# FFN units moved between head groups, ring rows paced, key heads turned ahead of query heads: a decoder layer on eight cores

## The chip, the cores and the metric

The kernel runs as one program on 8 cores of one Trainium2 chip, without exchange between the cores: core c computes tokens 128c to 128c+127 of 1024. The metric is the device time in microseconds of the slowest core; the numbers of separate runs are given with their median. Core 0 is the slowest in the profile and is the core that the rows below show, unless they name another.

## What is computed

One decoder layer on x (16 x 64 tokens of 512): causal grouped-query attention with rotary positions, in which every query head also attends to a second, latent set of keys and values; a linear cross attention to a context; and an FFN whose weights and activations pass through a quantize and dequantize step in blocks of 16. Cut to what matters:

```python
q, k, v = x @ w_q, x @ w_k, x @ w_v            # 32 query heads, 8 key heads of 128
lk, lv = (x @ w_lq) @ w_lk, x @ w_lv           # 32 latent heads
q, k, lk = rope(q), rope(k), rope(lk)
attn = causal_attn(q, repeat(k, 4), repeat(v, 4)); lat = causal_attn(q, lk, lv)
x = x + attn @ w_o + lat @ w_lo
x = x + xattn(layernorm(x), ctx)
Wg, Wu, Wd = int4_block_qdq of w_gate, w_up, w_down       # per row, blocks of 16 inputs
h = silu(A @ Wg.T * g) * (A @ Wu.T * g)                   # A: x in fp8 blocks
x = x + quant_act(h) @ Wd.T * gm
```

The FFN weights do not depend on x, so the kernel quantizes them on each core while the attention runs.

## The kernel before, in words

**The eight groups.** The attention is done in eight passes of `for g in range(KVH)`, one key head with its four query heads and four latent heads each; the text calls them the first to the eighth (last) group. On TensorE (PE) a group is: the score products (`Ssc`, after the mask's matmul at line 1391), the second half of the next group's query projection, the output projection of the group before in two calls of four heads, the key and value projection, the transposes of the probabilities (line 1420), the latent value projection, the attention-value products (`AV_full`, line 1437), the latent key projection (`lk`, line 1283), two half output projections, `turn_heads(g + 1)`, which transposes the nine roped heads of the next group into PSUM, and half of the query projection after that. DVE multiplies the projections by cosine and sine (lines 845 to 848), POOL adds the two products (`add_rope`, line 556), and TensorE waits for that in `turn_heads`. ACT then copies the turned heads out of PSUM, keys first and queries second, and the scores wait for both (`kT_rdy`, `qT_rdy`).

**The FFN units.** Between these steps stand 68 units of FFN weight work. A *turn* brings one tile of weights to the layout in which blocks of 16 lie along the free axis: TensorE transposes four 128 x 128 pieces into a PSUM bank, DVE takes block maxima and multiplies by their reciprocals (lines 869 to 875), ACT rounds in two steps (lines 664 and 666), POOL multiplies the scales back (`product`, line 564). Gate and up tiles (22 turns, the letter t) are then stored to DRAM by a DMA that ACT issues in `store_rows`, where it first waits for POOL's product; they come back later through gathers by index into a ring of 8 slots in SBUF (`fill_ring`, on POOL). The 12 down units (d) read their weights from the same ring and are not stored. A *back* turn (b for down, a for gate and up rows) transposes the quantized tile again; ACT copies a high half in fp16, DVE subtracts it to get the low half. The transposes of successive units use two PSUM banks, UB0 and UB1, in turn, so TensorE may start a unit only when DVE has read the unit two before it.

**What sets the order.** Nothing is scheduled by a program: every engine runs its own instructions in the order written, and waits on semaphores at the head of its queue. The sequence of units is the string `SCHEDULE`; where they stand is the table `PER_PLACE`, ten places for each of the eight groups, with the number of units at each place. On TensorE place 0 follows the second query half, place 1 the first output projection, place 2 lies inside the latent value projection, place 3 ahead of the attention-value products, place 4 ahead of lk, places 5, 6 and 7 around the two half output projections, place 8 behind `turn_heads`, place 9 ahead of the scores. In the last group, units of places 2 to 9 are taken two at a time, ahead of each single head of the last output projection. On ACT, the units of places 0 to 3 come behind the copies of the transposed probabilities, place 4 behind the copies of the attention-value products, places 5 to 7 **ahead of the key copies**, places 8 and 9 behind them. On DVE, places 0 and 1 come behind the softmax, the short rope behind place 1, the long rope of the latent keys behind place 4. On POOL, the rope additions stand ahead of the units of places 0, 3 and 5, and a unit's product, and a ring fill if the table `FILLS` has one, at the unit itself or the next.

Of the kernel before, what the change touches and what calls it, by code (L numbers as in the profile page):

```python
# [17 lines left out]
P = 128  # L18
# [6 lines left out]
GROUP = HEADS // KVH  # L25
HK = 2 * GROUP
# [137 lines left out]
def down_unit(c, o):  # L164
# [5 lines left out]
assert [u for kind, u in USES if kind == "turn"] == list(range(len(UNITS)))  # L170

PLACES = 10
PER_PLACE = ([0, 0, 0, 0, 0, 1, 0, 1, 1, 1] + [1, 1, 0, 1, 1, 1, 0, 1, 1, 1] * 4 + [1] * (2 * PLACES) +
             [1, 1, 0, 2, 2, 2, 1, 1, 1, 1])
assert sum(PER_PLACE) == len(SCHEDULE.replace(" ", ""))


# [47 lines left out]
def backs_before(v):  # L225
    return len([1 for k, _ in USES[:v] if k != "turn"])
# [49 lines left out]
class Memory:  # L276
# [122 lines left out]
    "const_ld x_ld ctx_ld ck_ld first_ld firstk_ld lq_ld cw_ld cq_ld ri_ld idx_ld w_ld0 w_ld1 wo_ld0 wo_ld1 wo_ld2 "  # L399
    "dve_own pool_own var_rdy root_rdy xn_rdy xT_full xT_rdy lq_full lq_rdy "  # L400
    "cT_full cT_rdy U_full U_rdy k_full kneg k_exp eT_full eT_rdy eT_rdy1 G_full GT_rdy M_full MT_rdy "
    "q_full kv_full lv_full lk_full rope_in roped v_rdy T_full qT_rdy kT_rdy mask_rdy S_full shifted exp_done "
    "p_rdy PT_full pT_rdy AV_full aT_rdy o_done zeroed "
    "wg_ld0 wg_ld1 turned ratio raised rounded quant stored0 stored1 stored2 stored3 stored4 "
    "back u_hi u_lo "
# [19 lines left out]
def layer_pass(nc, mem, dram, sem, sweep):  # L425

    s = sem
# [5 lines left out]
    M, D = mem, dram  # L433
    ident = M.ident
# [31 lines left out]
    with nc.Block() as block:  # L466
# [47 lines left out]
        def _(pool):  # L514
# [52 lines left out]
            def fill_ring(q):  # L567
                kind, r = RING_ITEMS[q]
                if q >= RING:
                    freed, count = ring_freed(q - RING)  # L570
                    pool.wait_ge(s[freed], count)
                if kind == "rows":
                    for place in range(UNIT_SLOTS):
                        pool.wait_ge(stored[place], stores_to(place, last_row_unit(r // FT)))
                if kind == "down":
                    n = rows_of(r)
                    gather(M.ring[0:n, q % RING, :], D["w_downT"], M.idx_mid[0:n, r:r + 1])\
                        .then_inc(ring_ld[q % RING], 16)
                else:
                    m, i = divmod(r, FT)  # L580
                    n = rows_of(i)
                    gather(M.ring[0:n, q % RING, :], D["scratch"][m], M.idx_mid[0:n, i:i + 1])\
                        .then_inc(ring_ld[q % RING], 16)

            def at_use(v):

                kind, u = USES[v]
                if v and rows_turn(v - 1):
                    product(USES[v - 1][1])
                if kind == "turn" and UNITS[u][0] == "down":  # L590
                    product(u)
                for q in FILLS[v]:
                    fill_ring(q)

            for r in range(3):
# [47 lines left out]
        def _(act):  # L643
# [41 lines left out]
                copy(M.vals[:, g % 2, to], src).then_inc(s["v_rdy"], 1)  # L685

            def keys(g):
                act.wait_ge(s["T_full"], g + 1)
                copy(M.keys[:, 0, :], M.S[:, 0:P])
                copy(M.keys[:, 1:, :], TB1).then_inc(s["kT_rdy"], 1)  # L690

# [106 lines left out]
            for n, c in enumerate(ORDER[:-1]):  # L798
                act.wait_ge(s["hT_full"], n + 1)
                for i0, i1, rows in tile_parts(c):  # L800
                    ins = copy(M.hT[0:rows, 0, i0:i1, :], HB[n][0:rows, i0 - 4 * c:i1 - 4 * c, :])
# [374 lines left out]
        def _(pe):  # L1176
            T = nc.tensor
# [108 lines left out]
            def turn_heads(g):  # L1286
                pe.wait_ge(s["roped"], 3 * g + 3)
                if g:
                    pe.wait_ge(s["aT_rdy"], 2 * g)
                    pe.wait_ge(s["shifted"], g)  # L1290
                else:
                    pe.wait_ge(s["eT_rdy"], KT - 1)
                    pe.wait_ge(s["eT_rdy1"], KT - 1)
                    pe.wait_ge(s["cT_rdy"], 1)
                T.transpose(M.S[:, 0:P], M.roped[:, HK * P:], ident)
                for a in range(HK):
                    ins = T.transpose(M.TB[:, a, :], M.roped[:, a * P:(a + 1) * P], ident)
                ins.then_inc(s["T_full"], 1)

# [446 lines left out]
```

## Time and profile before

| | us |
|---|---|
| median of 3 runs | 345.87 (345.37 to 346.69) |
| the profiled execution, device time | 347.45 |
| its span on core 0, first to last instruction | 345.8 |
| spans of cores 0 to 7 | 345.8, 339.3, 343.4, 334.9, 339.7, 336.3, 341.2, 336.0 |
| busy on core 0: PE, DVE, ACT, POOL | 303.9 (88%), 211.0 (61%), 137.9 (40%), 123.1 (36%) |
| heads of the 4th, 5th, 6th, 7th, 8th group turned from | 124.7, 152.6, 178.8, 206.4, 234.4 |
| end of the last output projection | about 268 |

Everything after 268 us (cross attention and the FFN itself) is the same in both kernels. The eight groups before it are a chain in which TensorE hardly rests, so a time is read there as the sum of TensorE's steps plus the waits in brackets: in a timeline a row's bracket gives the idle time ahead of it and the engine or DMA that ended it.

### The profile page before, as it was taken

The numbers are of one execution on the slowest core, as the hardware profiler recorded it, in microseconds if no ns is written. First come the engines' busy times: TensorE is split into PE (matmuls) and PEld (weight loads), VectorE is DVE, ScalarE is ACT, GpSimd is POOL, SyncE is SP. The second block draws the span as 40 slices with busy tenths as digits, with TensorE's granted clock in tenths as the row PEclk, the third lists the DMA queues.
The fourth block names the chain that finished last, engine by engine and source line by source line (L and its number), as shares of the span: only waits on it lengthen the run. The fifth ranks groups of instructions, "written<-read, shape, count | busy, mean of one in ns | idle before, by whom it ended". The sixth has DMA issues, their size and how long they took to land. (4 is left out here: it accounts for less than half of the span.)

```text
span 345.8 us, 4726 instructions; the slowest of 8 cores (334.9 to 345.8 us)
## 1 busy us (share of the span) xinstructions
PE 303.9 (88%) x1676; PEld 176.5 (51%) x1682; DVE 211.0 (61%) x486; ACT 137.9 (40%) x299; POOL 123.1 (36%) x127
## 2 busy tenths in 40 slices
PE   0999994999887969999998998999789799999974
PEld 0364563656444544764764664666354346644431
DVE  2552424995736859587586467562345885596893
ACT  3642231625623532454545454353245496003210
POOL 2115251334725573253274235357220148200240
PEclk9999998799998989999999999999899999999999
DMA  7998999703999499179369554637710000000001
GB/s 200 301 338 312 320 314 345 263 36 112 286 313 352 134 303 384 70 220 351 160 195 333 240 189 167 247 76 263 255 53 2 31 1 2 0 2 0 0 0 38
DMA packets 14269, 62.32 MB, mean 180 GB/s; under 512 B 1856, under 2 KB 2384, under 8 KB 11296
## 3 DMA queue, kind: packets, MB, share of 16 engines
q1 hardware_dynamic: 7072, 41.70, 36.0%
q0 software_dynamic: 3776, 14.11, 12.3%
q10 hardware_dynamic: 3392, 6.16, 4.9%
q8 instruction: 14, 0.23, 0.3%
q14 instruction: 15, 0.12, 0.1%
HBM read 56.06 MB, written 5.90 MB: 179 GB/s over the span
## 5 line engine op out<-in xcount | busy, mean ns | idle before, releaser
L1249 PE MATMUL PJ<-qkv_room,xT 128*128 128x512 f32 (+1 forms) x192 | 79.1, 549 | 0.0
L564 POOL TENSOR_TENSOR unit<-unit,u_scale 128x512 f32<-128x512 f32 (+2 forms) x34 | 35.9, 1056 | 69.2 <-ACT unit L666 69.0
L1305 PE MATMUL O<-wo,early 128*128 128x512 f32 x128 | 59.0, 595 | 1.2 <-ACT early L645 1.2
L1249 PEld LDWEIGHTS PJ<-qkv_room,xT 128*128 128x128 f32 x192 | 35.3, 198 | 25.5 <-issue 22.7
L556 POOL TENSOR_TENSOR roped<-rope 128x512 f32<-128x512 f32 (+1 forms) x24 | 24.0, 1000 | 59.0 <-DVE rope L848 58.9
L664 ACT ACTIVATE unit<-unit 128x512 f32<-128x512 f32 (+2 forms) x34 | 20.9, 614 | 53.3 <-DVE unit L875 53.1
L869 DVE TENSOR_REDUCE u_rec<-UB 128x32 f32<-128x512 f32 (+2 forms) x34 | 22.5, 663 | 19.5 <-DMA scratch<-unit 6.3
L1305 PEld LDWEIGHTS O<-wo,early 128*128 128x128 f32 x128 | 22.5, 190 | 21.3 <-issue 19.3
L518 POOL DMA_INDIRECT ring<-scratch,bits x22 | 21.4, 971 | 14.9 <-PE UB L1232 9.1
L881 DVE TENSOR_TENSOR wd_room<-UB,wd_room 128x512 f16<-128x512 f32 (+2 forms) x16 | 8.0, 521 | 30.0 <-ACT wd_room L645 30.0
L881 DVE TENSOR_TENSOR w_room<-UB,w_room 128x512 f16<-128x512 f32 (+1 forms) x22 | 14.3, 676 | 19.1 <-ACT w_room L645 19.1
L645 ACT ACTIVATE early<-TB 64x512 f32<-64x512 f32 (+1 forms) x32 | 18.1, 593 | 14.4 <-PE TB L1420 10.5
L875 DVE TENSOR_TENSOR unit<-UB,u_rec 128x512 f32<-128x512 f32 (+2 forms) x34 | 22.8, 671 | 1.2
L666 ACT ACTIVATE unit<-unit 128x512 f32<-128x512 f32 (+2 forms) x34 | 20.9, 614 | 1.1
L845 DVE TENSOR_TENSOR rope<-PJ,const 128x512 f32<-128x512 f32 (+1 forms) x24 | 13.2, 549 | 11.9 <-PE PJ L1283 8.8
L645 ACT ACTIVATE w_room<-UB 128x512 f16<-128x512 f32 (+2 forms) x23 | 13.0, 589 | 18.0 <-PE UB L1232 10.8
L1209 PE MATMUL UB<-const,w_room 128*128 128x128 f32 (+1 forms) x88 | 14.5, 294 | 6.5 <-DMA w_room<-w_gate,bits 4.6
L645 ACT ACTIVATE vals<-PJ 128x128 f32<-128x128 f32 (+1 forms) x16 | 6.9, 433 | 32.6 <-PE PJ L1249 32.6
L1209 PEld LDWEIGHTS UB<-const,w_room 128*128 128x128 f32 (+1 forms) x88 | 11.6, 151 | 14.3 <-issue 11.3
L620 POOL TENSOR_TENSOR qkv_room<-qkv_room,vals 128x512 f32<-128x512 f32 x7 | 7.3, 1044 | 24.6 <-DVE vals L1001 24.6
L1437 PEld LDWEIGHTS TB<-early,vals 128*128 128x128 f32 x128 | 15.3, 194 | 1.2 <-issue 1.1
L1437 PE MATMUL TB<-early,vals 128*128 128x128 f32 x128 | 15.9, 277 | 0.0
(247 smaller groups left out, 519.8 us busy)
## 6 DMA issues: line engine op xcount, KB each, us to landing
qkv_room<-w_qkv SPq DMA_DIRECT2D x7, 2560.0 KB, 14.1
wo<-w_o SPq DMA_DIRECT2D x16, 1024.0 KB, 18.8
scratch<-unit ACTq DMA_DIRECT2D x20, 256.0 KB, 7.4
wlk<-w_lk SPq DMA_DIRECT2D x8, 256.0 KB, 15.6
qkv_room<-w_qkv SPq DMA_DIRECT2D x1, 1536.0 KB, 15.1
qkv_room<-w_qkv SPq DMA_DIRECT2D x1, 1024.0 KB
scratch<-unit ACTq DMA_DIRECT2D x2, 192.0 KB, 9.8
ring<-scratch,bits POOLq DMA_INDIRECT x22, 6.1
```

The lines of the kernel that those rows point to most:

```text
L518: return pool.indirect_dma_start(out=out, out_offset=None, in_=table, in_offset=bass.IndirectOffsetOnAxis(ap=idx, axis=0))
L556: nc.gpsimd.tensor_tensor(M.roped[:, lo:lo + w], M.rope1[:, src], M.rope2[:, src], ALU.add).then_inc(s["roped"], 1)
L564: nc.gpsimd.tensor_tensor(unit, unit, spread(M.u_scale[0:n, u % UNIT_SLOTS, 0:w // BLK], w // BLK), ALU.mult)\
L645: return nc.scalar.activation(dst, src, ACT.Copy, scale=scale)
L664: nc.scalar.activation(unit, unit, ACT.Copy, scale=WS, bias=ROUND).then_inc(s["raised"], 1)
L869: own.link(V.tensor_reduce(rec, bank, AX.X, ALU.max, apply_absolute_value=True))
L875: V.tensor_tensor(blocks(unit_of(M, u)[0:n, 0:w]), bank, spread(rec, nb), ALU.mult)\
L881: ins = V.tensor_tensor(lo, bank, hi, ALU.subtract)
L1209: ins = T.transpose(bank[0:n, k, :], M.wraw[:, m, k, i * P:i * P + n], ident)
L1249: ins = T.matmul(out, lhs[:, k, :], rhs[:, k, :], start=(k == 0), stop=(k == KT - 1))
L1305: ins = T.matmul(M.O[:, :], M.aT[:, g % 2, kind * GROUP + h, :], M.wo[:, q % WO_SLOTS, h, :], start=(q + h == 0), stop=(q == 2 * KVH - 1 a ...
L1437: ins = T.matmul(M.TB[:, kind * GROUP + h, :], M.vals[:, g % 2, lo:lo + HD], M.pT[:, 2 * h + kind, :], start=True, stop=True)
```

## The change

Three things. (1) `PER_PLACE` gets a new table: the third, fourth and fifth group have nine units instead of eight (one more at place 6), the last has nine instead of twelve; the sequence of units is the same, so from the third group's place 6 on every unit stands one to three places earlier than before. (2) On POOL every ring fill from the third back turn on first waits until the back turn two before it is done. (3) `turn_heads` transposes the latent keys' heads (`range(GROUP, HK)`) ahead of the query heads and signals them by their own semaphore, `K_full`, for which ACT's key copies wait; the queries' copies still wait for all.

```diff
-PER_PLACE = ([0, 0, 0, 0, 0, 1, 0, 1, 1, 1] + [1, 1, 0, 1, 1, 1, 0, 1, 1, 1] * 4 + [1] * (2 * PLACES) +
-             [1, 1, 0, 2, 2, 2, 1, 1, 1, 1])
+PER_PLACE = ([0, 0, 0, 0, 0, 1, 0, 1, 1, 1] + [1, 1, 0, 1, 1, 1, 0, 1, 1, 1] + [1, 1, 0, 1, 1, 1, 1, 1, 1, 1] * 3 + [1] * (2 * PLACES) +
+             [1, 1, 0, 2, 1, 1, 1, 1, 1, 0])
...
                 for q in FILLS[v]:
+                    if backs_before(v) > 2:
+                        pool.wait_ge(s["back"], backs_before(v) - 2)
                     fill_ring(q)
...
             def keys(g):
-                act.wait_ge(s["T_full"], g + 1)
+                act.wait_ge(s["K_full"], g + 1)
...
                 T.transpose(M.S[:, 0:P], M.roped[:, HK * P:], ident)
-                for a in range(HK):
+                for a in range(GROUP, HK):
+                    ins = T.transpose(M.TB[:, a, :], M.roped[:, a * P:(a + 1) * P], ident)
+                ins.then_inc(s["K_full"], 1)
+                for a in range(GROUP):
                     ins = T.transpose(M.TB[:, a, :], M.roped[:, a * P:(a + 1) * P], ident)
                 ins.then_inc(s["T_full"], 1)
```

ACT's queue at the end of the third group, before. `unit 96x512` is the rounding of gate tile 10 (the last, 96 rows), `wd_room` the copy of a back turn, `scratch` a store, `keys` and `qT` the copies of the turned heads:

```order
L655 DMA scratch<-unit 128x512 [waits quant]
L664 ACTIVATE unit<-unit 96x512 [waits ratio]
L666 ACTIVATE unit<-unit 96x512 [waits raised]
L645 ACTIVATE keys<-S 128x128 [waits T_full]
L645 ACTIVATE keys<-TB 128x512
L645 ACTIVATE qT<-TB 128x512 [waits T_full]
L645 ACTIVATE wd_room<-UB 128x4x128 [waits back]
L655 DMA scratch<-unit 96x512 [waits quant]
```

The same queue now (line numbers are two higher):

```order
L657 DMA scratch<-unit 128x512 [waits quant]
L666 ACTIVATE unit<-unit 96x512 [waits ratio]
L668 ACTIVATE unit<-unit 96x512 [waits raised]
L647 ACTIVATE wd_room<-UB 128x4x128 [waits back]
L657 DMA scratch<-unit 96x512 [waits quant]
L647 ACTIVATE keys<-S 128x128 [waits K_full]
L647 ACTIVATE keys<-TB 128x512
L647 ACTIVATE qT<-TB 128x512 [waits T_full]
```

The copy of the back turn and the store of gate tile 10 have moved ahead of the key copies.

TensorE at the same place, before. `L1209 ... w_room` is the turn of an up tile, `L1225` a back turn, `L1218` a down turn out of the ring, `roped` the heads, `S` the scores, `L1249` the query halves, `L1305` the output projection:

```order
L1297 MATMUL TB<-const,roped 128x128 x8
L1225 MATMUL UB<-const,unit 128x128 x4
L1249 MATMUL PJ<-qkv_room,xT 128x512 x2
L1209 MATMUL UB<-const,w_room 128x128 x4
L1391 MATMUL S<-mask,ident 128x512
L1395 MATMUL S<-keys,qT 64x128 x8
L1249 MATMUL PJ<-qkv_room,xT 128x512 x2
L1218 MATMUL UB<-const,ring 128x128 x4
L1305 MATMUL O<-wo,early 128x512 x4
```

And now:

```order
L1227 MATMUL UB<-const,unit 128x128 x4
L1297 MATMUL S<-const,roped 128x128
L1299 MATMUL TB<-const,roped 128x128 x4
L1302 MATMUL TB<-const,roped 128x128 x4
L1211 MATMUL UB<-const,w_room 128x128 x4
L1251 MATMUL PJ<-qkv_room,xT 128x512 x2
L1220 MATMUL UB<-const,ring 128x128 x4
L1396 MATMUL S<-mask,ident 128x512
L1400 MATMUL S<-keys,qT 64x128 x8
L1251 MATMUL PJ<-qkv_room,xT 128x512 x2
```

The back turn stands ahead of the heads, the up tile ahead of the query half, and the down turn has moved from behind the scores to ahead of them.

TensorE in the last group, before, from the attention-value products on (`L1232` are back turns of rows out of the ring, `L1305` single heads of the output projection):

```order
L1437 MATMUL TB<-early,vals 128x128 x8
L1232 MATMUL UB<-const,ring 128x128 x8
L1305 MATMUL O<-wo,early 128x512
L1232 MATMUL UB<-const,ring 128x128 x8
L1305 MATMUL O<-wo,early 128x512
L1232 MATMUL UB<-const,ring 128x128 x8
L1305 MATMUL O<-wo,early 128x512
L1232 MATMUL UB<-const,ring 128x128 x8
L1305 MATMUL O<-wo,early 128x512
L1232 MATMUL UB<-const,ring 128x128 x4
L1232 MATMUL UB<-const,ring 128x96 x4
L1305 MATMUL O<-wo,early 128x512 x3
```

And now, its end:

```order
L1305 MATMUL O<-wo,early 128x512
L1234 MATMUL UB<-const,ring 128x128 x8
L1305 MATMUL O<-wo,early 128x512
L1234 MATMUL UB<-const,ring 128x96 x4
L1305 MATMUL O<-wo,early 128x512 x4
```

Five pairs of units have become three pairs and one unit; four heads follow in a row instead of three.

## Rows read from the trace of the kernel before

**Rows 1.** Timeline, PE: start, length (us), engine, line, tiles, count, [idle before <-releaser].

```profile
34.66 0.39 PE L1391 MATMUL S<-mask,ident 128*128 128x512 bf16 x1 [0.86 <-ACT keys L645]
...
58.82 1.94 PE L1209 MATMUL UB<-const,w_room 128*128 128x128 f32 x8 [4.55 <-DMA w_room<-w_gate,bits]
```

**Rows 2.** The same, end of the third and start of the fourth group.

```profile
124.68 0.33 PE L1295 MATMUL S<-const,roped 128*128 128x128 f32 x1 [2.87 <-POOL roped L556]
...
134.01 0.63 PE L1218 MATMUL UB<-const,ring 128*128 128x128 f32 x4 [0.69 <-DMA ring<-w_downT,bits]
```

**Rows 3.** Timeline, ACT, the same stretch: gate tile 10's rounding, then the keys.

```profile
126.92 0.63 ACT L664 ACTIVATE unit<-unit 96x512 f32<-96x512 f32 x1 [5.24 <-DVE unit L875]
...
128.12 0.26 ACT L645 ACTIVATE keys<-S 128x128 f32<-128x128 f32 x1
128.28 0.58 ACT L645 ACTIVATE keys<-TB 128x512 f32<-128x512 f32 x1
```

**Rows 4.** Timeline, POOL, the same stretch: a ring fill, the last rope, the product.

```profile
121.13 0.95 POOL L518 DMA_INDIRECT ring<-w_downT,bits  x1 [0.30 <-issue]
...
123.34 1.28 POOL L556 TENSOR_TENSOR roped<-rope 128x512 f32<-128x512 f32 x1
...
128.29 1.06 POOL L564 TENSOR_TENSOR unit<-unit,u_scale 96x512 f32<-96x512 f32 x1 [1.55 <-ACT unit L666]
```

**Rows 5.** Timeline of core 3, POOL: the same ring fill there.

```profile
111.71 0.95 POOL L518 DMA_INDIRECT ring<-w_downT,bits  x1 [0.27 <-issue]
```

**Rows 6.** Timeline of core 3, PE: the down turn that reads it.

```profile
122.77 0.60 PE L1218 MATMUL UB<-const,ring 128*128 128x128 f32 x4
```

**Rows 7.** Timeline, PE, core 0: fourth group from place 4, and the fifth's scores.

```profile
147.01 0.60 PE L1209 MATMUL UB<-const,w_room 128*128 128x128 f32 x4
147.44 1.02 PE L1283 MATMUL PJ<-wlk,lqT 128*128 128x512 f32 x2
...
152.61 0.27 PE L1295 MATMUL S<-const,roped 128*128 128x128 f32 x1
...
154.03 1.88 PE L1249 MATMUL PJ<-qkv_room,xT 128*128 128x512 f32 x4
...
156.97 0.39 PE L1391 MATMUL S<-mask,ident 128*128 128x512 bf16 x1 [0.62 <-ACT keys L645]
...
158.48 1.98 PE L1249 MATMUL PJ<-qkv_room,xT 128*128 128x512 f32 x4
...
183.62 0.39 PE L1391 MATMUL S<-mask,ident 128*128 128x512 bf16 x1 [1.25 <-ACT keys L645]
```

**Rows 8.** Timeline, DVE, fourth group: a turn, the long rope, a low part.

```profile
147.64 0.69 DVE L869 TENSOR_REDUCE u_rec<-UB 128x32 f32<-128x512 f32 x1
...
149.68 0.68 DVE L845 TENSOR_TENSOR rope<-PJ,const 128x512 f32<-128x512 f32 x1
150.28 0.75 DVE L848 TENSOR_TENSOR rope<-PJ,const 128x256 f32<-128x256 f32 x2
152.22 0.69 DVE L881 TENSOR_TENSOR wd_room<-UB,wd_room 128x512 f16<-128x512 f32 x1 [1.19 <-ACT wd_room L645]
```

**Rows 9.** Timeline, ACT: a rounding, the copies behind it, the fifth group's last rounding.

```profile
147.63 0.63 ACT L664 ACTIVATE unit<-unit 128x512 f32<-128x512 f32 x1 [2.56 <-DVE unit L875]
...
148.95 1.08 ACT L645 ACTIVATE early<-TB 128x512 f32<-128x512 f32 x2
...
181.62 0.63 ACT L664 ACTIVATE unit<-unit 128x512 f32<-128x512 f32 x1 [1.00 <-DVE unit L875]
```

**Rows 10.** Timeline, PE, last group: a pair of units and a head.

```profile
258.87 1.25 PE L1232 MATMUL UB<-const,ring 128*128 128x128 f32 x8
259.95 1.02 PE L1305 MATMUL O<-wo,early 128*128 128x512 f32 x2
```

**Rows 11.** Windows: us, PE, PEld, DVE, ACT, POOL busy, PEclk, DMA share, GB/s.

```profile
117.00:134.00 17.00, 13.25 (x59) 7.35 (x59) 12.49 (x24) 8.55 (x17) 8.24 (x8) 0.90 0.89 291
```

**Rows 12.** Timeline, DVE, last group: the scores' row maxima.

```profile
243.79 0.69 DVE L937 TENSOR_REDUCE bits<-S 128x8 f32<-128x512 f32 x1 [4.25 <-remote]
```

More of the change, by code:

```diff
@@ L401 @@
     "cT_full cT_rdy U_full U_rdy k_full kneg k_exp eT_full eT_rdy eT_rdy1 G_full GT_rdy M_full MT_rdy "
-    "q_full kv_full lv_full lk_full rope_in roped v_rdy T_full qT_rdy kT_rdy mask_rdy S_full shifted exp_done "
+    "q_full kv_full lv_full lk_full rope_in roped v_rdy K_full T_full qT_rdy kT_rdy mask_rdy S_full shifted exp_done "
     "p_rdy PT_full pT_rdy AV_full aT_rdy o_done zeroed "
```

## The prediction

> **What bounds the kernel now.** The page's table of engines comes first: TensorE is busy for most of the span and every other engine for less than two thirds, so the span is TensorE's own work plus what it waits for. The timeline of PE, read for its waits alone, then shows three kinds of them. TensorE waits for a DMA early (4.55 us at 58.82) [rows 1]; at the end of the third group it waits 2.87 us for the turned (roped) heads and, soon after, 0.69 us for ring rows [rows 2]; and at most score products it waits some tenths to 1.25 us for the keys [rows 1, 7]. The last thing to see is who is late there. On ACT the key copies begin when the rounding of the unit ahead of them ends, not when the heads have been turned: rounding starts at 126.92 [rows 3] and takes 1.32 for its two steps (147.63 to 148.95) [rows 9], and the keys start at 128.12 [rows 3]. So what the third to sixth group lose is set by the chain TensorE, DVE, ACT, POOL of one FFN unit, and by what stands ahead of the keys in ACT's queue. That queue is what the change rewrites.
>
> I count on core 0, the slowest, in its own profiled execution (347.45 us, of which 345.8 are the span); the median of the runs shown, 345.87, lies 1.6 us lower, and I add the sum to the median.
>
> **Parts that cost or give nothing.** *Pacing.* The new wait on POOL asks for the back turn that lies two back turns behind the place in hand. Where that is more than the fill asked for already (ring rows 0 to 8), POOL has just passed a product of a turn that TensorE issues after that back turn; from row 9 on it asks for the same or less. So it never holds. What is left are 22 added instructions on an engine that is idle most of the time: 0. *Keys first.* In the first group ACT is free, so the 0.86 us wait [rows 1] falls by half of the heads' turning, 0.98 (152.61 to 154.03 less a unit of 0.43) [rows 7], that is by some 0.45. On core 0 this is lost again in the 4.55 us for the gathered rows at 58.82 [rows 1], which land when they land. I take 0; at best it is -0.4. In the later groups the keys wait for ACT's queue, and turning them first gives nothing.
>
> **Third group.** The moved unit is gate tile 10, from place 7 to place 6; the back turn behind it goes ahead of the heads, up tile 0 to place 8, and the first down turn of the second chunk from the next group's place 0 to place 9, ahead of the scores. The heads don't move: POOL ends the last rope at 123.34 + 1.28 = 124.62 [rows 4], with the same queue ahead of it, and TensorE starts at 124.68 [rows 2]. So the extra unit hides in the 2.87 us. Behind the heads it turns. Gate tile 10 still gets its ratio when DVE reaches it, for rounding at 126.92, done by 128.2. Now the back turn's copy stands next (0.6, to 128.7), then gate tile 10's store, which waits for POOL's product, 128.29 + 1.06 = 129.35 [rows 4], and about 0.4 for its issue. The keys start at 129.75 instead of 128.12, 1.6 later, and are ready 0.74 after that (128.28 + 0.58 - 128.12) [rows 3], at 130.5. And the down turn now stands ahead of the scores. It needs the ring piece that POOL issued at 121.13 [rows 4]; it waited for it until 134.01 [rows 2], so this landed at about 133.95, and POOL's order up to that issue is unchanged. So: down turn at 134.0, scores from 134.45 to 135.8 (1.51 before, 156.97 to 158.48 [rows 7], less some 0.2 of waiting for the queries), the second half of the next queries 1.8, one unit 0.43: the output projection starts at 138.05. Before it was 134.01 + 0.46 = 134.47. **+3.6**, of which 0.43 is work. Two bounds. Core 3 issued its piece at 111.71 and did that turn at 122.77 without a wait [rows 5, 6]: if core 0's landed in time, only the keys' 1.6 would stay. And after the 4.55 us of rest eight transposes took 1.94 us [rows 1], where the nine of the heads take 0.98: a rest of 3.4 ahead of the down turn can bring the slower pace again, up to +2.5 more. I take the middle one, since it is this core's own landing.
>
> The Trainium skill, "DMA: Bandwidth & Descriptors", section "Queues, rings and completion order", says that each DMA engine goes round robin between the queues that have work, a packet at a time. Three queues were at work here, at 291 GB/s from 117 to 134 [rows 11]. By that rule this piece and the one ahead of it, 0.52 MB, would take some 5.4 us at a third of the rate and land near 126.5, before the down turn asks for it, and the sum would be that of rival B. The trace disagrees, with 12.8 us from issue to landing, and I go by the trace.
>
> **Fourth group**, counted from the end of the attention-value products (0 = 147.01 before) [rows 7]. Before, it took 11.5 us from there to the end of the scores (158.48), with five units and some 0.8 of waits; a sixth unit of 0.43 (147.01 to 147.44) makes 11.1 of work. TensorE wants place 7 at 5.6 (152.61 - 147.01). Now place 4 is a back turn, and DVE must wait for ACT's copy of it, as at 152.22 [rows 8]. ACT: rounding of place 3 until 1.65, two copies of 1.08 [rows 9] until 2.7, the back turn's copy until 3.25. DVE: low part 0.65 until 3.9, rope 1.3 (149.68 to 150.28 + 0.75) until 5.2, turn at place 5, 2.0 (147.64 to 149.68) [rows 8], until 7.2, turn at place 6 until 9.15. Place 7 needs the PSUM bank of place 5: TensorE gets it at 7.25. Heads until 8.7; place 8 needs place 6's bank and ends at 9.6; half the queries until 11.35; place 9 needs place 7's low part, and ACT copies that only behind the rounding of place 6 (10.4) and a store (10.8): copy 11.25, low part 11.95, unit until 12.4. Keys until 12.0, queries 12.5, scores end at 13.75 instead of 11.5. **+2.3**, bounds 0.43 (the unit alone) and 2.7.
>
> **Fifth group**, counted from the end of the scores (158.48 before). Place 0 is a back turn now, and its copy stands behind ACT's copies of the probabilities, so DVE gets past it at 11.55, past the turn of place 1 at 13.6, a short rope 14.2, the turns of places 3 and 4 at 17.75, the long rope 19.0, the back turn of place 5 at 21.3 (ACT is there at 20.6), and the turns of places 6 and 7 at 22.85 and 24.85. Before, place 7's rounding began at 181.62 [rows 9], that is at 23.1. The keys follow it in both. **+1.8**, bounds 0.43 and 2.2.
>
> **Sixth and seventh group**: ten units as before, in another mix. By the same steps the sixth ends as it did (+0.1). In the seventh a back turn at place 0 makes place 2 wait 0.9 for its bank. **+1.0**, bounds 0 and 1.5.
>
> **Last group.** Three units fewer. A pair of units and one head of the output projection take 259.95 + 1.02 - 258.87 = 2.1 there [rows 10], a head alone 0.9. Before, the last two pairs and the head between them took 3.05; now one unit and a head take 1.5: **-1.55**.
>
> **Sum**: 3.6 + 2.3 + 1.8 + 1.0 - 1.55 = 7.15; 345.87 + 7.15 = **353.0 us**. The low ends (1.6, 0.43, 0.43, 0, -1.55, -0.4) add to +0.5, the high ends to about +11.
>
> **Rivals.** *A, faster.* TensorE's own work decides: keys and banks are ready when it asks. The place is ACT's queue ahead of the keys in groups three to six: if the copies begin within 0.3 us of the keys' own turning there, the waits of 0.62 and 1.25 [rows 7], each with some 0.2 for the queries, go, for 0.43 of work each; third group 0, last -1.55. That is -0.4 - 1.0 - 1.55 = -2.95: 342.9. For it: in the third group a unit does hide in the 2.87. Against it: rows 3, where the keys follow the rounding. 0.14.
> *B, slower by less.* The ring piece is there in time, as on core 3: the third group costs 1.6, the sum is +5.15, 351.0. 0.15.
> *C, about the same.* The fourth to seventh group cost near their low ends, because DVE and ACT catch up where I have them wait, and the third its 1.6: +1.0, 346.9. 0.10.
> *D, slower, less a chance event.* In the last group DVE of core 0 got the scores' signal 4.25 us late [rows 12], and TensorE paid 2 us or more; nothing in the change touches it. If it is absent afterwards, 350. 0.05.
>
> **How the numbers follow.** Forecast 0.56, A 0.14, B 0.15, C 0.10, D 0.05. The forecast by itself runs from 350.5 to 356. The range reaches down to 345.5, which leaves out A, and up to 356.5, which leaves out some 0.04. A difference under 0.5% (344.1 to 347.6) is about what a measurement of this kernel can't tell from none: faster 0.14, same 0.10, slower 0.76.
>
> **What would show it.** In the PE timeline of the changed kernel: ahead of the score products at the end of the third group a wait of 3 us or more for a ring DMA (none: B); key copies on ACT of core 0 some 5 us after the heads start, behind a store; in the fourth group waits of the transposes of places 7 and 8 for DVE, together 2 us; in the fifth a wait for keys of 1.5 or more; in the last group four lone heads behind the last unit. The forecast is wrong if the wait for keys is gone in the fourth and fifth group, or if the three moved units show no wait for a bank.

## The result: slower by 3.55%, beyond the forecast's range

The changed kernel takes **358.3 us** (median of 357.34, 359.38 and 358.32) where the kernel before takes 345.6. The ratio, taken of the means of all comparable runs with the profiled execution of the kernel before among them, is 1.0355, 95% interval 1.031 to 1.040, or +12.3 us. The forecast was 353.0, the range 345.5 to 356.5: the sign is right, the size is not. Runs in which one die (cores 0 to 3 or 4 to 7) ran at a lower clock and over 1% longer are left out of all comparisons; where few are left, no interval stands.

The profiled execution (357.34 us) has another slowest core. Core 0, on which the forecast was counted, is now the fastest:

```profile
core 0: 339.2 us, clock 0.992
core 1: 348.4 us, clock 0.980
...
core 3: 351.3 us, clock 0.977
core 4: 355.9 us, clock 0.976
...
core 6: 355.3 us, clock 0.981
```

To see where the time went, each core's span is cut at the rows in which the heads of a group are turned (`S<-const,roped`), and at the first transposes of the cross attention (`TB<-const,qkv_room`). Differences of their start times, in us:

| stretch | before, 8 cores | changed, 8 cores | before, core 0 | changed, core 4 |
|---|---|---|---|---|
| 4th to 5th heads | 26.1 to 28.9 | 31.05 to 38.0 | 27.9 | 37.1 |
| 5th to 6th | 26.16 | 27.1 (die 0), 28.0 (die 1) | 26.16 | 28.0 |
| 6th to 7th | 27.65 | 28.1 | 27.65 | 28.1 |
| 7th to 8th | 28.01 | 29.07 | 28.0 | 29.1 |
| 8th to cross attention | 42.4 to 42.8 (die 0), 38.66 (die 1) | 36.95 (die 0; core 3 37.1), 41.8 to 43.7 (die 1) | 42.4 | 41.9 |

The last two columns differ by 9.1 + 1.8 + 0.45 + 1.05 - 0.5, less 1.9 since core 4 reaches its fourth heads at 122.76 and core 0 did at 124.68: +10.0, against 10.1 between the two spans. Nearly all is lost between the fourth and the fifth heads.

The timeline of TensorE (PE) on the changed kernel's core 4 shows the place, as [rows 2] did before (start, length, engine, line, tiles, count, [idle before]):

```profile
122.76 0.33 PE L1297 MATMUL S<-const,roped 128*128 128x128 f32 x1 [1.47 <-POOL roped L556]
...
131.85 1.09 PE L1220 MATMUL UB<-const,ring 128*128 128x128 f32 x4 [4.45 <-DMA ring<-w_downT,bits]
132.73 0.63 PE L1396 MATMUL S<-mask,ident 128*128 128x512 bf16 x1
133.30 1.97 PE L1400 MATMUL S<-keys,qT 128*64 128x128 f32 x16
135.20 2.95 PE L1251 MATMUL PJ<-qkv_room,xT 128*128 128x512 f32 x4
...
138.43 3.60 PE L1310 MATMUL O<-wo,early 128*128 128x512 f32 x8
```

TensorE rests 4.45 us for the ring rows, with the scores queued behind that turn, and then works slowly: the scores take 1.97 where 1.09 is usual. The windows of the same core (PE, PEld, DVE, ACT, POOL busy, granted clock, DMA share, GB/s) give the granted clock as 0.50, the lower of the two levels, 1.2 GHz, after the 4.45 us of rest:

```profile
131.80:136.80 5.00, 4.95 (x23) 3.26 (x24) 3.30 (x6) 1.29 (x3) 0.59 (x2) 0.50 1.04 400
```

Core 1 rested 2.71 us there, and its clock stayed up:

```profile
130.88 0.63 PE L1220 MATMUL UB<-const,ring 128*128 128x128 f32 x4 [2.71 <-DMA ring<-w_downT,bits]
...
134.93 2.31 PE L1310 MATMUL O<-wo,early 128*128 128x512 f32 x5
```

So from this turn to the output projection it is 4.05 us on core 1 (cores 2 and 6 alike; core 6 rested 3.19), 5.6 on core 3, which rested 6.4, and 6.6 on core 4. Why the longer rest cost less is in the windows of half a microsecond. On both cores the granted clock falls to 0.50 soon after 130 us, within the rest, and is up again soon after 136.5. Core 4's rest ended at 131.85, so it worked through some 5.3 us of that stretch, core 3's at 133.61, so it worked through 3.3. At half speed that loses about 2.7 and 1.65 us; measured are 2.5 and 1.6. Cores 0, 5 and 7 did not wait for the ring.

Core 6 is only 0.6 us shorter than core 4 and had no such loss: its third group costs 2.8 us more than core 0's did before, and its part after the start of the cross attention, the same in both kernels, takes 71.5 us (68.8 to 71.5 over the cores, 69.0 on core 4). So the clock alone does not make this execution slow; several cores are late, each for its own sum of reasons.

In the fourth group, core 4 again, against [rows 7], two turns wait for DVE:

```profile
150.96 0.60 PE L1227 MATMUL UB<-const,unit 128*128 128x128 f32 x4
...
155.47 0.66 PE L1220 MATMUL UB<-const,ring 128*128 128x128 f32 x4 [0.89 <-DVE wd_room L883]
155.96 1.88 PE L1310 MATMUL O<-wo,early 128*128 128x512 f32 x4
159.33 0.66 PE L1227 MATMUL UB<-const,unit 128*128 128x128 f32 x4 [1.49 <-DVE unit L877]
159.82 0.27 PE L1297 MATMUL S<-const,roped 128*128 128x128 f32 x1
```

And what [rows 12] showed on die 0, the late signal to DVE in the last group, is now on die 1, on all four of its cores. Here DVE and POOL of core 4:

```profile
255.67 0.69 DVE L939 TENSOR_REDUCE bits<-S 128x8 f32<-128x512 f32 x1 [5.59 <-remote]
```

```profile
253.08 0.95 POOL L518 DMA_INDIRECT ring<-scratch,bits  x1 [0.30 <-issue]
```

The scores had ended at 249.9. POOL was in the middle of eight ring fills, one every 1.25 us, of which that row is the last; DVE went on 1.6 us after its end, 5.8 us after the scores. Three questions follow: does the ring's landing make the loss at the fourth heads, do the bank waits make the rest, and what has the late signal to do with it?

### The profile page after: what moved, and what is told of

Read it like the earlier page. It is cut to its first block and busy times, and to the rows that moved or that the text cites. A ratio compares the mean times of both kernels' runs of the same rounds, so it can differ in the third digit from the quotient of the medians.

```text
span 355.9 us, 4732 instructions; the slowest of 8 cores (339.2 to 355.9 us)
## 1 busy us (share of the span) xinstructions
PE 306.4 (86%) x1682; PEld 176.0 (49%) x1682; DVE 211.2 (59%) x486; ACT 138.4 (39%) x299; POOL 122.8 (34%) x127
## 3 DMA queue, kind: packets, MB, share of 16 engines
q0 software_dynamic: 3776, 14.11, 12.3%
## 5 line engine op out<-in xcount | busy, mean ns | idle before, releaser
L1251 PE MATMUL PJ<-qkv_room,xT 128*128 128x512 f32 (+1 forms) x192 | 77.8, 542 | 0.0
L883 DVE TENSOR_TENSOR wd_room<-UB,wd_room 128x512 f16<-128x512 f32 (+2 forms) x16 | 8.0, 521 | 29.8 <-ACT wd_room L647 28.7
L647 ACT ACTIVATE w_room<-UB 128x512 f16<-128x512 f32 (+2 forms) x23 | 13.1, 589 | 16.7 <-PE UB L1234 12.3
L1211 PEld LDWEIGHTS UB<-const,w_room 128*128 128x128 f32 (+1 forms) x88 | 10.5, 143 | 14.9 <-issue 8.5
L1442 PE MATMUL TB<-early,vals 128*128 128x128 f32 x128 | 15.7, 276 | 0.0
## 6 DMA issues: line engine op xcount, KB each, us to landing
scratch<-unit ACTq DMA_DIRECT2D x20, 256.0 KB, 10.1
```

Of the source, the lines that this page charges most:

```text
L647: return nc.scalar.activation(dst, src, ACT.Copy, scale=scale)
L883: ins = V.tensor_tensor(lo, bank, hi, ALU.subtract)
L1211: ins = T.transpose(bank[0:n, k, :], M.wraw[:, m, k, i * P:i * P + n], ident)
L1251: ins = T.matmul(out, lhs[:, k, :], rhs[:, k, :], start=(k == 0), stop=(k == KT - 1))
L1442: ins = T.matmul(M.TB[:, kind * GROUP + h, :], M.vals[:, g % 2, lo:lo + HD], M.pT[:, 2 * h + kind, :], start=True, stop=True)
```

## Experiments

**The two small edits alone.** The old table; pacing and keys first stay.

```diff
-[1, 1, 0, 1, 1, 1, 1, 1, 1, 1] * 3 + [1] * (2 * PLACES) +
-[1, 1, 0, 2, 1, 1, 1, 1, 1, 0]
+[1, 1, 0, 1, 1, 1, 0, 1, 1, 1] * 3 + [1] * (2 * PLACES) +
+[1, 1, 0, 2, 2, 2, 1, 1, 1, 1]
```

> The old table of places with the two small edits of the change: ring fills paced, key heads turned first. Theory 1 (the table makes the whole loss, the small edits cost nothing): within 0.5% of the kernel before, 344.5 to 347.5 us; the first group's wait for keys falls by about 0.45, later ones stay. Theory 2 (pacing holds ring fills back, so that rows come late): slower by 2 us or more, with POOL waiting for a back turn ahead of its ring fills. Theory 3 (keys first pays in every group): faster by 1 to 3 us, the waits for keys of groups three to six under 0.3 us.

Measured: 1.0005 (0.997 to 1.004). The wait for keys of the first group falls from 0.86 to 0.42; the later ones stay (0.62 and 1.24 in the fourth and fifth group, as in [rows 7]). Theory 1: the two small edits by themselves cost nothing, and the loss comes in with the table.

**One unit put back** behind the scores: the rows of the third and fourth group.

```diff
-[1, 1, 0, 1, 1, 1, 1, 1, 1, 1] +
-[1, 1, 0, 1, 1, 1, 1, 1, 1, 1] +
+[1, 1, 0, 1, 1, 1, 1, 1, 1, 0] +
+[2, 1, 0, 1, 1, 1, 1, 1, 1, 1] +
```

> The changed kernel with one unit put back: the down turn of the third group's place 9, which stands ahead of the scores, goes to place 0 of the fourth group, behind the second query half, where it was. Theory 1 (on the cores whose ring rows land late, TensorE rests ahead of this turn with the scores queued behind it, and then runs at the lower clock): the time from the fourth heads to the fifth falls by 4 to 6 us on the late cores, and the kernel takes 352 to 355 us instead of 358.9. Theory 2 (the loss of the third to fifth group is the chain of DVE and ACT behind nine units, wherever the ninth stands): the wait moves to the next place, and the kernel stays at 357 us or more.

Measured: 354.4 us, ratio 1.020 (1.013 to 1.028). On cores 2 to 7 (cores 0 and 1 have a granted clock of 0.91 in this profile) the fourth to the fifth heads take 32.5 to 32.6, the one that waits for the ring too (0.66 us, on core 3). So the scatter of 31 to 38 us is gone with the down turn that stood ahead of the scores: theory 1 for the late cores. But theory 2 has a share: the lowest value is 1.5 above the changed kernel's 31.05, since with two units at place 0 the turn of place 1 waits 1.1 for DVE on most cores.

**Ring pieces issued earlier.**

```diff
-                    if g == 2 and place in (0, 1, 3, 4):
-                        fill_ring(KT + (0, 1, 3, 4).index(place))
+                    if g == 2 and place in (0, 1):
+                        for i in range(2):
+                            fill_ring(KT + 2 * place + i)
```

> The changed kernel with the four ring pieces of the second down chunk issued by POOL at places 0 and 1 of the third group, two at each, instead of 0, 1, 3 and 4; so the last one is issued some 8 to 10 us earlier, ahead of SP's loads of that group. Theory 1 (the landing of that last piece, slowed by SP's loads, is what the down turn waits for): no core waits for the ring in the third group, the keys' lateness of 1.6 us is left there, and the kernel takes 351 to 354 us. Theory 2 (transfers of all cores share what the memory gives, so an earlier issue only delays other rows): a wait of the same size stays at the ring, or comes up at the rows of w_up or w_o, and the kernel takes 356 us or more.

Measured: 354.6 us, 1.018 (1.012 to 1.025), half a microsecond above theory 1's range. No core waits for the ring in the third group, and the fourth to the fifth heads take 31.05 or 31.06 on all eight. Core 5 (PE):

```profile
129.53 0.66 PE L1221 MATMUL UB<-const,ring 128*128 128x128 f32 x4 [0.16 <-DVE wd_room L884]
130.63 0.39 PE L1397 MATMUL S<-mask,ident 128*128 128x512 bf16 x1 [0.45 <-ACT keys L648]
...
134.40 3.60 PE L1311 MATMUL O<-wo,early 128*128 128x512 f32 x8
```

POOL issued the last of the four pieces there at 113.63, ahead of SP's 2.5 MB load of projection weights at 117.98, and on the eight cores this piece landed 4.4 to 6.4 us after its issue; in the changed kernel it was issued 2.9 to 3.8 us behind that load on every core, and took 8.0 to 14.4 on the seven cores with a landing on record. So some 6 us of the loss (1.0355 less 1.018; with both intervals 3 to 9) are the landing and the rest it brings. What is left, 31.05 against 26.14, is no matter of the ring.

**Nine units in the fifth group alone**, eleven in the last: the rows of the third, fourth and last group.

```diff
-[1, 1, 0, 1, 1, 1, 1, 1, 1, 1] +
-[1, 1, 0, 1, 1, 1, 1, 1, 1, 1] +
...
-[1, 1, 0, 2, 1, 1, 1, 1, 1, 0]
+[1, 1, 0, 1, 1, 1, 0, 1, 1, 1] +
+[1, 1, 0, 1, 1, 1, 0, 1, 1, 1] +
...
+[1, 1, 0, 2, 2, 2, 1, 1, 1, 0]
```

> The kernel before with keys first and pacing, and of the table one step alone: nine units in the fifth group, eleven in the last (its place 9 empty), third and fourth group as before. Theory 1 (a ninth unit costs what its bank waits and its own 0.43 us are; in the fifth about 1 to 1.8, with 0.5 to 1.5 in the sixth and seventh, less about 0.5 in the last): 346.5 to 348.5 us. Theory 2 (every ninth unit costs a third of the whole loss of 13 us): 349.5 us or more.

Measured: 354.6 us, a single run without an interval (the profile is of an execution of 355.0), which by its number is theory 2, and a miss for mine. By stretches: on die 0 the fifth to the sixth heads take 27.5, then 29.1 and 28.4, and 38.0 at the least in the last (38.0, 38.0, 39.5, 40.7): +1.35 + 1.45 + 0.4 - 0.6 = +2.6 over the kernel before, near what I had set. On die 1 the last two are 29.8 to 31.6 and 41.0 to 43.6. The slowest core lies on that die; its surplus is not units but late signals, in the seventh group too. The same turn on PE, core 4 and then core 1:

```profile
222.20 1.11 PE L1240 MATMUL UB<-const,ring 128*128 128x128 f32 x4 [2.07 <-DVE wd_room L889]
```

```profile
217.76 0.66 PE L1240 MATMUL UB<-const,ring 128*128 128x128 f32 x4 [0.62 <-DVE wd_room L889]
```

ACT took the turned probabilities 1.2 us after TensorE began them on die 0, 2.6 on die 1.

**Early ring pieces in the kernel before**, by the same four lines.

> The kernel before with the four ring pieces of the second down chunk issued at places 0 and 1 of the third group. Theory 1 (their landing costs the kernel before up to 1.6 us on late cores, where the down turn stands behind the scores): no wait for the ring there, the time from the fourth heads to the fifth is 26.1 to 27.1 us on all cores, and the kernel is 0.5 to 1.5 us faster, 345 to 346.5. Theory 2 (an earlier issue delays the rows of w_up or w_o as much): no gain, or slower by up to 2 us.

Measured: **343.1 us, ratio 0.990 (0.987 to 0.992)**, faster than both kernels. The fourth to the fifth heads take 26.14 on all eight cores (26.1 to 28.9 before): theory 1, with a gain of some 3.6 us that is more than twice what I had named.

**The ninth unit at place 2** instead of 6, early pieces.

```diff
-[1, 1, 0, 1, 1, 1, 1, 1, 1, 1] * 3
+[1, 1, 1, 1, 1, 1, 0, 1, 1, 1] * 3
```

> The changed kernel with early ring pieces, and the ninth unit of the third, fourth and fifth group at place 2 (inside the latent value projection) instead of place 6. Theory 1 (the fourth group loses 3.2 us because the units of places 4 to 7 follow each other faster than DVE works them off, so that places 6 and 7 wait 0.9 and 1.5 us for a bank): with the unit at place 2 these waits are under 1 us together, the time from the fourth heads to the fifth falls from 31.05 to 28 to 29.5 us, from the fifth to the sixth to 26.6 to 27, and the kernel takes 350 to 352 us. Theory 2 (nine units are too many for DVE and ACT in any order): the waits come up at other places, 31 us and 354 us stay.

Measured: 353.7 us, 1.021 (1.014 to 1.028). The fourth to the fifth heads take 27.8 to 28.4 instead of 31.05, with no wait for a bank above 0.45 us left at places 4 to 7: the 3.2 us of the fourth group are the spacing of its units. The fifth group then takes 29.4 on die 1 and 30.4 on die 0, not 26.6 to 27; the heads wait 1.69 for the rope behind DVE's chain, and the turn at place 2 waits 1.66 to 1.75 on die 0 (core 0 below), 0.74 on die 1:

```profile
170.42 0.52 PE L1227 MATMUL UB<-const,ring 128*128 128x128 f32 x3 [1.66 <-DVE wd_room L890]
```

So theory 1 holds in the fourth group and theory 2 in the fifth, and the total is that of the early pieces alone.

**Idle matmuls ahead of the down turn** in the changed kernel.

```diff
+                    if (c, o) == (1, 0):
+                        keep_busy(18, bank.rearrange("p k n -> p (k n)"))
```

> The changed kernel with 18 idle bf16 matmuls of 128x512 (about 0.21 us each, 3.8 us) on TensorE ahead of the down turn that waits for the ring in the third group, so that TensorE doesn't rest there. In the changed kernel the way from this turn's start to the output projection took 4.05 us on cores that rested up to 3.2 us, and 5.6 and 6.6 us, at a granted clock of 0.5, on those that rested 6.4 and 4.5. Theory 1 (the rest brings the lower clock, and that is 1.6 to 2.5 us of the loss on the late cores): this way takes 4.05 us on all cores, those that land late too; cores whose rows land early lose up to 3.8 us, and the slowest core gains 1 to 2.5: 356 to 357.5 us. Theory 2 (what is slow there is the transfers that share the memory with TensorE's operands, not the rest): still 5.6 to 6.6 us on the late cores, and 358 us or more.

Measured: 355.8 and 354.9 us, two runs, where the kernel before takes 346.0 on that chip: some 9.3 us more instead of 12.3. From the down turn's start to the output projection it is 4.02 to 4.06 us on all eight cores. Core 3, which had taken 5.6, and core 4, which had taken 6.6:

```profile
130.53 4.56 PE L1184 MATMUL UB<-idle 128*128 128x512 bf16 x18
134.92 0.60 PE L1222 MATMUL UB<-const,ring 128*128 128x128 f32 x4
...
138.95 3.60 PE L1312 MATMUL O<-wo,early 128*128 128x512 f32 x8
```

```profile
133.34 0.63 PE L1222 MATMUL UB<-const,ring 128*128 128x128 f32 x4 [0.74 <-DMA ring<-w_downT,bits]
...
137.40 3.17 PE L1312 MATMUL O<-wo,early 128*128 128x512 f32 x7
```

On core 4 the rows came 9.6 us after its heads (123.72), as late as in the changed kernel, and with the DMA at 374 GB/s (400 there) the granted clock from 133.3 to 137.4 is 1.00, as it was on core 1 of the changed kernel at 398 (131.8 to 136.8). So it was not the load on memory that slowed TensorE. Theory 1: it is the rest that brings the lower clock, and the clock is worth 1.6 to 2.5 us of the loss on the cores that rest long.

**Holding POOL's burst**, by the same two lines in the kernel before and in the changed one.

```diff
+                    if g + 2 == KVH and place == 7:
+                        pool.wait_ge(s["shifted"], KVH)
```

> The kernel before; POOL waits at place 7 of the seventh group until DVE has taken the last score products, and only then goes on with its burst of ring fills. In every profile so far DVE of the four cores of one die takes these products 4 to 6 us late, and only there. Theory 1 (what is late is the signal, and POOL's burst of six to eight indirect DMAs makes it so): the late signal is gone on both dies, the stretch from the eighth heads to the cross attention falls from 42.5 to 38.7 us there, and the kernel takes 342 to 344 us where the kernel before takes 346 to 347. Theory 2 (the signal is late by itself, whatever POOL does): it stays, and the kernel takes as long as before. Theory 3 (the rows that are held back then come late for the last units): a wait for the ring in the last group, 347 us or more.

> The changed kernel with POOL held as in the run of the kernel before: at place 7 of the seventh group until DVE has taken the last score products. Theory 1 (POOL's burst makes the signal late): the stretch from the eighth heads to the cross attention falls from 42 to 37 us on the die that has the late signal, the kernel takes 352.5 to 354.5 us. Theory 2 (late by itself): 42 us stay there, and 358 us in all.

Measured: 352.1 us, 1.017 (1.010 to 1.024), and 358.2 us, 1.035 (1.029 to 1.041). In the kernel before all three theories miss; in the changed one the number is theory 2's, its mechanism is not. In both the late signal to DVE is gone on all cores, and in its place the next one, to ACT, is late, on the four cores of one die again: by 5.8 to 6.4 us in the kernel before, by 4.4 to 4.8 in the changed one. Kernel before with the hold, core 0, ACT and then POOL:

```profile
251.16 1.21 ACT L647 ACTIVATE early<-TB 64x512 f32<-64x512 f32 x2 [11.12 <-remote]
```

```profile
239.64 0.95 POOL L518 DMA_INDIRECT ring<-scratch,bits  x1 [6.54 <-DVE s_sb L942]
...
248.39 0.95 POOL L518 DMA_INDIRECT ring<-scratch,bits  x1 [0.30 <-issue]
```

TensorE had begun the transposes that ACT waits for at 244.0; usually ACT follows 1.2 us later; the 11.12 in the bracket is all of its idle time. Here it came 1.8 us after the end of POOL's eight fills. On the other die the same hold costs nothing (38.66). The signal follows the burst.

**The burst cut in three**, by two holds between the late signals. In the kernel before with early pieces:

```diff
+                    if g + 2 == KVH and place == 9:
+                        pool.wait_ge(s["shifted"], KVH)
+                    if g + 1 == KVH and place == 3:
+                        pool.wait_ge(s["pT_rdy"], 2 * KVH)
```

> The kernel before with early ring pieces, and POOL's burst of ring fills in the last group cut in three: it waits at place 9 of the seventh group until DVE has taken the last score products, and at place 3 of the last group until ACT has copied the last turned probabilities. In the run with the one hold the late signal moved behind the burst (from DVE's scores to ACT's probabilities, 18.2 us after the heads instead of 12.3). Theory 1 (signals of TensorE come late on one die while POOL issues a burst, so shorter bursts between the signals leave them on time): the stretch from the eighth heads to the cross attention is 38.7 to 39.5 us on all cores, and the kernel takes 339.5 to 341.5 us, where early pieces alone take 343.1. Theory 2 (they come late there whatever the burst's length): 41 us or more stay on one die, and 343 us or more.

Measured: 342.9 us, 0.993 (0.989 to 0.996), no gain over the early pieces alone (0.990). The stretch is 38.67 on die 0 and 39.5 to 40.5 on die 1, between the two theories. The last part of the cut burst still has five fills, and on die 1 ACT takes the turns among them some 0.6 to 1.9 us late. The slowest core is another one there, so the total doesn't show it.

The changed kernel with both (holds at places 8 and 1):

> The changed kernel with early ring pieces and with POOL's burst of the last group cut in three (holds at place 8 of the seventh and place 1 of the last group). Theory 1 (early pieces take the ring wait out, the cut takes most of the late signal out; what is left is the table's own cost): the stretch from the eighth heads to the cross attention is 37 to 38.5 us on all cores, the sum over the kernel before with the same two edits (342.9 us) is +1.7 for the keys and +3.2 for the bank waits and the unit (fourth heads to fifth, 26.1 to 31.05), +0.95 to 1.9, +0.45 and +1.05 in the next three, -1.7 in the last: 348.5 to 350 us, still slower than the kernel before. Theory 2 (the loss of the slowest core has another cause that the stretches of the profile don't show): 353 us or more.

Measured: 352.5 us where the kernel before took 349.5 on that chip, 1.0085 (1.004 to 1.013). The eighth heads to the cross attention take 36.9 to 37.1 us on all eight cores. On core 2, of the die that had the late signal of the fifth group in this run (28.0 to 28.1 from the fifth to the sixth heads), DVE takes the scores as soon as they are there:

```profile
249.51 0.69 DVE L944 TENSOR_REDUCE bits<-S 128x8 f32<-128x512 f32 x1
```

The number lies between those of the two theories, on a chip on which the kernel before is slower too. Against the kernel before with both edits it is 1.0085 / 0.9926 = 1.016, with both intervals some 1.010 to 1.022, or 3.5 to 7.7 us; the holds stand at other places there and the chips differ. The lowest values of the stretches give 4.9 + 0.95 + 0.45 + 1.05 - 1.7 = 5.65. So the table's own cost, waits for banks above all, is some 5.5 us, and the other 7 of the 12.3 are landing, clock and late signals that the changed kernel has over the one before. With early pieces alone the two kernels differ by 1.018 / 0.990 = 1.029, or 10 us: the early pieces gave the changed kernel 6 and the kernel before 3.6. So of the 7 some 2 go with the landing and the clock and 4 to 5 with the cut burst, each known to 2 or 3 us only.

## Why the prediction missed, step by step

**Pacing and keys first: 0.** Right. Of the keys, the 0.44 us of the first group are gained and not seen in the total, as said.

**Third group: +3.6. This is the step that failed**: the 2.5 us for the clock behind the rest were left out of its sum, and it measured +5.9 on the slowest core. The mechanism is the forecast's: the down turn ahead of the scores waits for the ring, the keys come 1.6 later. On core 0 of the changed kernel ACT's key copies start 5.08 us after its heads (118.09), behind the store's wait, as written down:

```profile
122.80 0.33 ACTq L657 DMA_DIRECT2D scratch<-unit  x1
123.17 0.28 ACT L647 ACTIVATE keys<-S 128x128 f32<-128x128 f32 x1 [1.06 <-POOL unit L564]
```

Without a ring wait the output projection starts 9.67 after the heads, on cores 0 and 7, where it was 8.0 at the least: 1.67, the forecast's low end. On core 4 the rows came 9.1 us after its heads (131.85 less 122.76), where I had 9.3: landing and wait are the forecast's there. What failed is the pace behind the wait. I had named "up to +2.5 more" as a bound and left it out; from the down turn to the output projection core 4 takes 6.6 us, not 4.05, at a granted clock of 0.50, and its output projection starts 15.7 after its heads against 9.8 for core 0 before: +5.9.

The fault behind it is "I take the middle one, since it is this core's own landing": one core in one execution was counted, while the time is that of the slowest of eight. Core 0's own landing came early in the changed kernel. Which core is late changes with the run, and core 6 comes within 0.6 us of core 4 with 2.8 in this step and no loss of clock.

How the miss of 5.3 us adds up: on core 4 the third group is 2.3 above the forecast, the fourth 0.9, the fifth 0, the sixth and seventh 0.5, the last 1.05, and core 4 began 1.9 earlier: 2.85. The other 2.5 or so lie in the scatter between executions: the median is 1.6 below the profiled execution in the kernel before, and 1.0 above it in the changed one.

**The landing.** Behind the 2.5 MB load the piece took 8.0 to 14.4 us from issue to landing, ahead of it 4.4 to 6.4. The Trainium skill, "DMA: Bandwidth & Descriptors", section "Queues, rings and completion order", lets each DMA engine go round robin between the queues that have work, a packet at a time. The 5.4 us that I worked out from it for the piece behind the load, an estimate, are met on no core of the changed kernel: there the trace disagrees, with 8.0 us at the least, as the forecast held. The run with the early pieces is no test of it, since the load came 4.35 us after the piece (core 5). Rival B was right in its outcome on three cores of eight (0, 5 and 7 don't wait for the ring), but the landings were 8.5 us on core 0 and 8.0 on core 7, not 5.4, and those cores don't set the time.

**Fourth group: +2.3.** It is +3.2: from the end of the attention-value products to the end of the scores 14.7 us (150.96 to 165.6 on core 4), where I had 13.75 and the kernel before 11.5. The waits are at places 6 and 7 (0.89 and 1.49), with 0.29 and 0.16 behind the heads; I had let place 6 through and put 1.6 at place 7. The chain DVE, ACT, DVE is the right one (place 2 instead of 6 takes it away), and its size was 0.9 too low, above my bound of 2.7.

**Fifth group: +1.8.** It is +0.95 on the die without late signals, half of it, and the wait for keys behind it is 1.31, not "1.5 or more" (1.25 before). On the other die it is +1.8, as forecast, but that is luck, since the reason is another: ACT gets the turned probabilities 0.87 us later. ACT of the changed kernel, core 0 and then core 4:

```profile
164.10 1.21 ACT L647 ACTIVATE early<-TB 64x512 f32<-64x512 f32 x2 [0.81 <-PE TB L1425]
```

```profile
175.64 1.21 ACT L647 ACTIVATE early<-TB 64x512 f32<-64x512 f32 x2 [1.68 <-PE TB L1425]
```

**Sixth and seventh: +1.0.** +0.45 and +1.05, 1.5 in all, my upper bound. The wait at place 2 of the seventh group is 0.74 (core 0; I had 0.9).

**Last group: -1.55.** On the die without late signals it is 38.66 to 36.95, -1.7. On the other nothing is saved (41.8 to 43.7 against 42.4 to 42.8): there DVE waits for the end of POOL's burst, however few units follow. The slowest core lies on that die in the profiles of the changed kernel and its variants without the cut burst, but for the one with the unit put back, where it is core 0 at a granted clock of 0.91; so the one gain of the change hardly reaches the time.

**Rivals.** A (faster) is refuted: the keys followed ACT's queue. C is refuted by the fourth group's 3.2 and the 1.5 of the sixth and seventh. D took the late signal for a chance event of core 0 that "nothing in the change touches". It is no chance event of that core: it is on one die in every profile without the cut burst, and it moves with POOL's burst. The change makes it dearer: eight fills back to back instead of seven, 1.25 us each, and DVE takes the scores 5.7 to 6.2 us after their end instead of 4.4 to 4.8.

## What to carry to other kernels

Where a step waits for a transfer, take the landing and the wait from several cores, not from the core that happened to be slowest in one profile, and where rows of the kernel before show a slow pace behind a rest, put it into the sum. Ahead of the scores in TensorE's queue stands only what is sure to be there; issuing four gathers earlier, so that the last one stands ahead of a large load, was worth 1% by itself, more than any rearrangement of the units tried here. Work moved out of a last stage pays only if nothing else ends that stage.

## What was not expected of the hardware

On the four cores of one die, which die changes from run to run, signals of TensorE to DVE and ACT come late while POOL issues ring fills back to back, one every 1.25 us. In the last group DVE took the scores 3.4 to 4.8 us after their end with a burst of seven fills (kernel before, the two small edits, early pieces), and 4.2 to 6.4 us with eight (changed kernel and the variants with more units in the middle groups), 0.1 to 2.6 us after the end of the burst's last fill. With a hold the delay moved behind the burst, to ACT. With three fills at most between two signals nothing measurable was left (36.9 to 37.1 us on all eight cores); where five were left in one part, 1 to 2 us were. That the burst decides when the signal comes is shown by these runs; why only one die at a time has it, and whether the fills' descriptors, the memory or the signals' own way hold it up, stays open.
